# Destination numbers and edge kinds as bytes in the score pass of a graph layer

**Profiler page.** How to read it: one execution, slowest core, us unless ns; L and a number is a source line. 1 busy time by engine, 2 the same in 40 slices (tenths; PEclk the granted TensorE clock), 3 DMA queues, 4 the chain that set the end, 5 groups by cost and what they waited for, 6 DMA issues and landing times. The chain is left out here.

```text
span 3073.1 us, 47664 instructions
## 1 busy us (share of the span) xinstructions
PE 2280.6 (74%) x11244; PEld 1401.9 (46%) x11245; DVE 1997.9 (65%) x3232; ACT 876.2 (29%) x2856; POOL 1539.0 (50%) x1462
## 2 busy tenths in 40 slices
PE   7998266766776676676766738888884999967997
PEld 4554123333333333333333426666663566546886
DVE  6778356666666666666666879999995667532111
ACT  2321000000000000000000138888881455541221
POOL 2235555555555555555555236666665544214442
PEclk9999567666667666666666669999996999988999
DMA  2225578888888888888888716666663453354551
GB/s 95 88 93 172 165 245 267 272 272 266 260 272 265 276 273 268 276 266 272 261 268 261 198 69 225 226 231 225 226 217 114 144 172 137 131 199 160 176 181 56
DMA packets 328404, 632.83 MB, mean 206 GB/s; under 512 B 33906, under 2 KB 219254, under 8 KB 314907
## 3 DMA queue, kind: packets, MB, share of 16 engines
q1 hardware_dynamic: 250251, 369.55, 35.5%
q0 software_dynamic: 77824, 262.55, 27.9%
q10 hardware_dynamic: 272, 0.00, 0.0%
HBM read 457.76 MB, written 175.16 MB: 206 GB/s over the span
## 5 line engine op out<-in xcount | busy, mean ns | idle before, releaser
L773 POOL DMA_INDIRECT s_kv<-kv_d,s_index x832 | 789.0, 948 | 602.6 <-issue 327.1
L903 PE MATMUL s_q_ps<-q,s_is_dst 128*128 x2496 | 595.1, 360 | 353.8 <-DVE s_key L827 181.4
L823 DVE TENSOR_TENSOR s_key<-s_kv,s_rel_ps 128x1024 f32<-128x1024 f32 x208 | 252.6, 1215 | 477.2 <-remote 443.4
L903 PEld LDWEIGHTS s_q_ps<-q,s_is_dst 128*128 128x128 bf16 x2496 | 232.8, 114 | 560.3 <-issue 478.2
L1235 PE MATMUL a_sum_ps<-a_w,a_is_dst 128*128 128x260 f32 x1664 | 394.1, 390 | 105.5 <-DVE a_odd_sums L1200 85.2
L1146 ACT ACTIVATE a_w<-a_v,a_ex 128x64 f32<-128x64 f32 x1664 | 408.7, 334 | 67.8 <-DMA a_v<-v_d 55.1
L1235 PEld LDWEIGHTS a_sum_ps<-a_w,a_is_dst 128*128 128x128 f32 x1664 | 308.6, 190 | 190.9 <-DVE a_odd_sums L1200 127.3
L908 PE MATMUL s_rel_ps<-rel,s_is_kind 64*128 64x64 bf16 x2496 | 263.8, 219 | 92.4 <-issue 92.2
L908 PEld LDWEIGHTS s_rel_ps<-rel,s_is_kind 64*128 64x128 bf16 x2496 | 140.8, 106 | 374.0 <-issue 370.0
L1163 POOL TENSOR_TENSOR a_w<-a_v,a_ex 128x1024 f32<-128x1024 f32 x104 | 201.8, 1941 | 160.9 <-DMA a_v<-v_d 111.6
L832 DVE TENSOR_REDUCE s_part<-s_key 128x16 f32<-128x1024 f32 x208 | 253.7, 1220 | 10.7
(11 more groups left out here) (312 smaller groups left out, 3069.1 us busy)
## 6 DMA issues: line engine op xcount, KB each, us to landing
v_d<-s_kv SPq DMA_DIRECT2D x208, 512.0 KB
a_v<-v_d SPq DMA_DIRECT2D x104, 1024.0 KB, 4.8
s_local<-local_d SPq DMA_DIRECT2D x106, 256.0 KB
xh_d<-h_hid SPq DMA_DIRECT2D x24, 1024.0 KB, 6.7
s_kind<-type_d SPq DMA_DIRECT2D x212, 64.0 KB
s_kv<-kv_d,s_index POOLq DMA_INDIRECT x832
kv_d<-pkv SPq DMA_DIRECT2D x50, 256.0 KB, 2.0
wd<-in_L_ffn_Wd SPq DMA_DIRECT2D x8, 1024.0 KB, 11.9
```

The source lines that it names most:

```text
L773: nc.gpsimd.indirect_dma_start(out=kv[:, g * GROUP + b, :], out_offset=None, in_=R["kv"], in_offset=bass.IndirectOffsetOnAxis(ap=index[:, ...
L823: nc.vector.tensor_tensor(by_head(key[:, b]), by_head(kv[:, g * GROUP:(g + 1) * GROUP, 0:C]), rel_ps[b][:, 0:GROUP, None, :].broadcast_to( ...
L903: nc.tensor.matmul(q_ps[b][:, u, :], is_dst[:, h, e], M["q3"][:, bass.ds(regs[g % GROUPS * GROUP + u], 1), j, :] .rearrange("p a c -> p (a ...
```

**Starting point.**

| | before |
|---|---|
| median of 3 runs, us | 3080.25 (3079.14 to 3080.32) |
| profiled execution, its own time, us | 3074.88 |
| its span, us | 3073.1 |
| PE / DVE / ACT / POOL busy, share of the span | 74% / 65% / 29% / 50% |
| DMA, mean over the span, GB/s | 206 |
| hardware queue q1, MB, share of 16 engines' span | 369.55, 35.5% |
| software queue q0, MB, share of 16 engines' span | 262.55, 27.9% |

**Computes.**

```python
xn = _layernorm(x)
enh = xn + 0.1 * query_emb
Q, K, V = (enh @ Wq + bq), (enh @ Wk + bk), (enh @ Wv + bv)      # (N, 4, 64)
rel = rel_w[edge_relations]                                      # 64 kinds of edge
mod_k = K[src] + 0.2 * rel[:, None, :]
scores = einsum('ehd,ehd->eh', Q[dst], mod_k) / D ** 0.5
# then: softmax of scores over the edges of each dst, weighted sum of V[src]
```

**Patch.** The rows are stored as bytes and loaded as bytes into two buffers each; ScalarE copies each half's rows into one bf16 buffer, and VectorE compares from that. The next row load waits for the widening in place of the comparison, and ScalarE's other work is put in another order around the widenings. In the stage before, edges outside the tile's block get the number 255, in one VectorE step more, and kinds are kept from falling below zero.

```diff
-        local_b = sb("t_local_b", [TS_ROWS, TS_COLS * P], BF16)
-        type_b = sb("t_type_b", [TS_ROWS, TS_COLS * P], BF16)
+        local_b = sb("t_local_b", [TS_ROWS, TS_COLS * P], U8)
+        type_b = sb("t_type_b", [TS_ROWS, TS_COLS * P], U8)
...
-            st.mark(nc.vector.tensor_copy(by_tile(type_b), field(2)))
+            st.mark(nc.vector.tensor_scalar(by_tile(type_b), field(2), 0.0, None, ALU.max))
...
-            nc.vector.tensor_copy(by_tile(local_b), local[:]).then_inc(S["back"], 1)
+            then(nc.vector.scalar_tensor_tensor(out=low[:], in0=local[:], scalar=-255.0, in1=valid[:],
+                                                op0=ALU.add, op1=ALU.mult))
+            nc.vector.tensor_scalar(by_tile(local_b), low[:], 255.0, None, ALU.add).then_inc(S["back"], 1)
...
-        local = sb("s_local", [P, 2, HALF * P], BF16)
-        kind = sb("s_kind", [P, 2, GROUP * P], BF16)
+        local_in = sb("s_local_in", [P, 2, HALF * P], U8)
+        kind_in = sb("s_kind_in", [P, 2, GROUP * P], U8)
+        local = sb("s_local", [P, HALF * P], BF16)
+        kind = sb("s_kind", [P, GROUP * P], BF16)
...
-                sp.dma_start(local[:, h, :], row(R["local"], n)).then_inc(rows_in[h], 16)
+                sp.dma_start(local_in[:, h, :], row(R["local"], n)).then_inc(rows_in[h], 16)
...
-                    sp.wait_ge(S["onehot_ready"], i * (RING // 2) + h + 1)
+                    sp.wait_ge(S["widened"], i * (RING // 2) + h + 1)
...
+            def widen(i, h):
+                n = i * (RING // 2) + h
+                act.wait_ge(rows_in[h % 2], (i * RINGS + h // 2 + 1) * 48)
+                act.wait_ge(S["onehot_ready"], n + 1)
+                nc.scalar.copy(local[:], local_in[:, h % 2, :])
+                nc.scalar.copy(kind[:], kind_in[:, h % 2, :]).then_inc(S["widened"], 1)
...
             def turn(i, more):
-                for g in range(4):
-                    if more:
-                        next_indices(g, i)
+                if more:
+                    next_indices(0, i)
+                widen(i, 2)
+                if more:
+                    next_indices(1, i)
                 scores(0, i)
                 if more:
-                    next_indices(4, i)
+                    next_indices(2, i)
+                widen(i, 3)
+                if more:
+                    next_indices(3, i)
...
                 scores(1, i)
                 if more:
+                    next_indices(4, i)
+                widen(i, 4)
+                if more:
                     next_indices(5, i)
...
-                if more:
-                    next_indices(6, i)
+                scores(2, i)
                 act.wait_ge(S["ss_ready"], i + 1)
                 nc.scalar.copy(mvs, mv_ps[:]).then_inc(S["mvs_ready"], 1)
-                scores(2, i)
...
                 if more:
+                    next_indices(6, i)
+                    widen(i, 5)
                     next_indices(7, i)
                 scores(3, i)
...
-                dve.wait_ge(rows_in[h], n)
-                nc.vector.tensor_scalar(is_dst[:, h, :], local[:, h, :], M["lane"][:], None, ALU.is_equal)\
+                dve.wait_ge(S["widened"], n + 1)
+                nc.vector.tensor_scalar(is_dst[:, h, :], local[:], M["lane"][:], None, ALU.is_equal)\
...
-         "local": dram("local_d", (TS_ROWS + 2, TS_COLS * P), BF16), "type": dram("type_d", (TS_ROWS + 2, TS_COLS * P), BF16),
+         "local": dram("local_d", (TS_ROWS + 2, TS_COLS * P), U8), "type": dram("type_d", (TS_ROWS + 2, TS_COLS * P), U8),
```

More of the change, by code:

```diff
@@ L10 @@
 I32 = mybir.dt.int32
+U8 = mybir.dt.uint8
 ALU = mybir.AluOpType
@@ L660, in stage_scores @@
         xnt_in = sem("s_xnt_in")
-        names = ("index_ready key_added onehot_ready qr_done qr_free reduced part_used steps "
+        names = ("index_ready key_added widened onehot_ready qr_done qr_free reduced part_used steps "
                  "mk_done mv_done sq_ready mvs_ready ss_ready rr_ready vkv_ready skv_ready rkv_ready mks_ready "
-                 "dots_done dots_added")
+                 "dots_done dots_added started")
         S = {n: sem("s_" + n) for n in names.split()}
@@ L671, in rows_of @@
             def rows_of(h, n):
-                sp.dma_start(local[:, h, :], row(R["local"], n)).then_inc(rows_in[h], 16)
+                sp.dma_start(local_in[:, h, :], row(R["local"], n)).then_inc(rows_in[h], 16)
                 for k in range(2):
-                    sp.dma_start(kind[k * NREL:(k + 1) * NREL, h, :],
+                    sp.dma_start(kind_in[k * NREL:(k + 1) * NREL, h, :],
                                  R["type"][bass.ds(n, 1), k * GROUP * P:(k + 1) * GROUP * P]
@@ L753, in turn @@
                 if more:
+                    next_indices(6, i)
+                    widen(i, 5)
                     next_indices(7, i)
                 scores(3, i)
+            act.wait_ge(S["started"], 1)
+            for h in range(2):
+                widen(0, h)
             for g in range(RING):
@@ L779, in onehots @@
             def onehots(h, n):
-                dve.wait_ge(rows_in[h], n)
-                nc.vector.tensor_scalar(is_dst[:, h, :], local[:, h, :], M["lane"][:], None, ALU.is_equal)\
+                dve.wait_ge(S["widened"], n + 1)
+                nc.vector.tensor_scalar(is_dst[:, h, :], local[:], M["lane"][:], None, ALU.is_equal)\
                   .then_inc(S["steps"], 1)
-                nc.vector.tensor_scalar(is_kind[:, h, :], kind[:, h, :], M["lane64"][:], None, ALU.is_equal)\
+                nc.vector.tensor_scalar(is_kind[:, h, :], kind[:], M["lane64"][:], None, ALU.is_equal)\
                   .then_inc(S["onehot_ready"], 1)
@@ L837, in _ @@
             nc.vector.memset(key[:, 1, 0, 0:1], 0.0).then_inc(S["qr_free"], 2)
+            dve.sem_inc(S["onehot_ready"], 1)
+            dve.sem_inc(S["started"], 1)
             nc.vector.memset(mks, 0.0).then_inc(S["mks_ready"], 1)
@@ L841, in _ @@
             dve.wait_ge(S["qr_free"], 2)
-            onehots(0, 48)
+            onehots(0, 0)
             with dve.Fori(0, RTURNS) as i:
@@ L847, in _ @@
                     if g % 2 == 0:
-                        onehots((h + 1) % 2, (i * RINGS + (h + 1) // 2 + 1) * 48)
+                        onehots((h + 1) % 2, i * (RING // 2) + h + 1)
                     group(i, g)
@@ L895, in _ @@
                     if b == 0:
-                        pe.wait_ge(S["onehot_ready"], i * (RING // 2) + g // 2 + 1)
+                        pe.wait_ge(S["onehot_ready"], i * (RING // 2) + g // 2 + 2)
                     pe.wait_ge(S["qr_free"], i * RING + g + 1)
```

**Estimate beforehand.** The prediction took DMA transfers to bound the score pass: three quarters of 61 us saved on row loads, plus 4 us of cost at the start, -46 + 4 = -42 us, gave 3038 us, range 3014 to 3080.

**Effect.** Change in run time: +0.16%.

| | before | after |
|---|---|---|
| median, us | 3079.23 (3068.80 to 3084.75, 42 runs) | 3083.76 (3077.80 to 3089.69, 41 runs) |
| ratio to the kernel before | 1 | 1.0016 (95%: 1.0011 to 1.0020) |
| profiled execution, its own span, us | 3073.1 | 3084.6 |
| ACT busy, share of the span | 29% | 34% |
| DMA, mean over the span, GB/s | 206 | 198 |

The change took 21.1 MB off the hardware queue and the kernel became 4.5 us slower. The two intervals don't meet, so a few microseconds either way hang on the chip; what both say is that the 42 us that were forecast are not there.

A forecast was written before the change was run, and what follows sets the result against it.

The forecast's parts named there:

- neither it nor VectorE fills the pass. Transfers set the pace: Score pass: GpSimd, busy 789 us, and VectorE, idle 443.4 us, don't fill it; data queues at 85.8% together bound it.
- The sum of the bytes: Row loads of the score pass: halving them saves 61 us if bytes are the cost; three quarters counted, 46 us.
- the quarter: Row loads: packets of half the size keep their fixed part, so only three quarters of the 61 us were counted.
- The widening: ScalarE in the score pass: two copies per half, 1.1 + 0.6 us, 104 times, about 180 us, hidden behind VectorE's work.
- The start: Before the score pass's first comparison: one more VectorE pass and a first widening cost about 4 us once.
- The other side: Score pass: row packets cost their slot at any size, or widening holds VectorE up: 3084 us; slower by over 0.2%: 0.08.

**Why the prediction was wrong.**

**Main cause.** The forecast was 3038 us, 42 us saved, because transfers were taken to set the pace of the score pass. Measured were 3083.76 us, within 0.2% of the kernel before, which had been given a chance of 0.08. Transfers don't set it. The pace is set by how long GpSimd needs to issue the gathers (four for each group of four tiles), and after them TensorE's signal and VectorE's addition: eight gathers at 1.25 us, some 2 us, 1.22 us and under 1 us make about 13.5 us for two groups, and 13.21 us were measured. The change takes away no gather, so its bytes bought 6 to 12 us instead of 46, and it lost about 10 us by starting the first gather later. One more gather per group with next to no bytes made the kernel 280 us slower (3340.87 us), while halving the bytes of every gather, 109 MB less, gave 14 us (ratio 0.9955 to 3060.79 us, the kernel before on that chip).

**The step that failed** is "neither it nor VectorE fills the pass. Transfers set the pace". It rested on two readings. VectorE's 443.4 us of idle time that ended with "remote" were read as waits for gathered rows. The semaphore records show the rows of one group there 46 us ahead of its addition, and the store that waits for all rows of a group was issued at least 2.2 us ahead of the addition in all groups but the first eight. What ended 84 of the 87 waits over 1 us was TensorE's signal, 6.8 us behind its product in that group. And DMA engines busy for 85.8% were read as full. With 38 MB of row loads less on them the share fell to 80.4% and the kernel gained 10.4 us, a tenth of the 117 us that the queue's time per byte makes of it. That GpSimd was busy for only 789 us of the pass was no acquittal either: it issues without a break, then waits for an addition that waits for the issue to be over. Two engines that take turns in one loop are both half idle and both on the path.

**The sum of the bytes.** The bytes taken off the row loads were priced at 61 us, by 3.0 us per MB, and 46 of these were counted. How much of a packet's time is fixed, for which the quarter was held back, no run shows. With the row loads of the kernel before shortened alone it was 0.27 us per MB. With the numbers of the changed kernel put back to bf16 alone (both with the early indices told of below) it was 0.40 to 0.57. The 21.1 MB are worth 6 to 12 us.

**The widening.** The estimate of 1.1 and 0.6 us per half was right (1.045 and 0.612 us), and so was it that it stays hidden: with all its widenings, and the first gather indices made ahead of them, the kernel is 12.6 us faster than before.

**The start.** 4 us were set down for one VectorE pass and the first widening. What it cost is that ScalarE makes the first gather indices behind the arrival of the first rows and two widenings: the first gather starts 8.5 us later, and since the gathers are the path, this stays to the end. With the indices put first again and nothing else changed, the first gather was back at 349.4 us and the kernel was 9.9 us faster (3049.84 against 3059.71 us on one chip). The further VectorE pass in the stage before delays the first gather of that variant by no more than 0.3 us (349.1 us in the kernel before). This term was mis-sized, by the same error: the order of ScalarE's first instructions looked free while the gathers weren't seen as the path.

**The other side.** The forecast named 3084 us as the way to come out slower, by packets that cost their slot at any size or by a widening behind late rows that holds VectorE up. The measured 3083.76 us is that number by another road, and that they agree is luck. Where each gather brought half the bytes, the packets of the gather queue fell by a third, and the pace all but stayed (13.10 us for two groups, 13.21 us in the kernel before on another chip). A widening behind late rows did cost something, but once, at the start, and by way of the gather indices. It is about 10 us lost at the start and 6 to 12 us given by the bytes, and the rest, within some microseconds, is not explained and differs from chip to chip: the changed kernel measured 1.0016 of the kernel before in the first comparison and 0.9986 on another chip.

**What to carry to other kernels.**

Before a byte is priced, ask what comes last in the loop: follow one group through its issue, its arrival, the signal and the use, with times. If the data arrives long before it is used, neither the DMA engines' busy share nor a wait labelled "remote" makes the stage a matter of bytes. And where indirect gathers are issued from GpSimd in a loop with other engines, count gathers, not bytes, and let nothing stand ahead of the first one: what shortens this pass is fewer gathers, or an index made earlier.

**What the runs showed of the hardware that was not expected.**

Most of TensorE's signals come late while GpSimd issues indirect gathers. In the kernel before, 33 of 195 recorded signals fell inside an unbroken run of gathers, though such runs cover 73% of the time; 153 came 0.5 to 3.5 us behind a run's end, at a median of 2.05 us behind it for all that came after an end. It is no strict rule: of 78 recorded signals whose product ended inside a run with over 1 us of it left, 16 came within 0.3 us, 12 later in the run and 50 behind its end. With five gathers per group, runs of 12.2 us that cover 78% of the time, 63 of 182 fell inside and 106 behind. VectorE's and ScalarE's signals pass: all 382 and 98 that are recorded inside runs of the kernel before stand within 13 ns of their instruction's end. In the changed kernel a multiplication ends at 1043.37 us, amid eight gathers, and the product that waits for it starts at 1043.62. No run took the gathers away while it kept the signals, so the link is shown by the times in the traces and by the cost of the fifth gather, not by its mechanism; and as the ends of products are modelled, it stays open whether the signal is held or the product itself ends late.

An indirect gather of 128 rows takes 0.946 us to issue (median), at 2 KB per row, and 0.949 us at 1 KB; the next follows 0.30 us later.
